# A selective-scan layer on one core: another order for the shared PSUM bank and SP's transfers, a later softplus part on VectorE, three slots for C's rows, diagonals in 4 KB runs

## The chip, the cores and the metric

One core of one Trainium2 chip. The metric is the device time of one launch of the whole program in microseconds (us). The kernel before took 33336.7 us, the median of 3 runs (33336.26 to 33353.55).

## What is computed

Two layers over `x`, 32 images of 96 channels and 56x56 pixels, all in float32. Layer 0 is a ConvNeXt block (7x7 depthwise convolution, layer norm over channels, a 96-384-96 MLP with GELU, a residual). Layer 1 normalises each image, applies SiLU, cuts the image into windows of 8x8 pixels and runs a selective state-space block on each window of 64 tokens:

```
xz = ln(h) @ in_proj_w;  xc, z = split(xz)                  # 192 channels each
xc = silu(conv3x3_depthwise(xc) + conv_b)
xs = [rows, columns, rows reversed, columns reversed]       # 4 directions k
dts, Bs, Cs = x_proj_w[k] @ xs[k]                           # 6, 16 and 16 rows
delta = softplus(dt_w[k] @ dts + dt_b[k])
state = state * exp(delta * A) + (delta * u) * B            # 192 channels x 16 states, 64 steps
y     = sum over states of state * C   (+ D * u)
out   = h + (ln(sum of the four y) * silu(z)) @ out_proj_w;   x + alpha * out
```

## The kernel before, in words

Layer 0 runs first and leaves two tensors in DRAM, `act_d` and `base_d`. The change touches layer 1 only. Layer 1 works on tiles of 8 windows, 512 tokens (`TOK`); there are 196 tiles (`NT`).

**Steps.** A tile has 48 steps (`STEPS1`), 24 for each of two directions f (rows, columns; the reversed ones are the halves h = 1 of the same f). A step s is half a unit: 32 channels J (`PHASE_J`), one half h (`PHASE_H`), 4 of the 8 windows. For step p:
- PE writes 32 small matmuls into PSUM `dbu[p % 2]` (L1096): (delta * u) times B. The B rows stand as diagonals in `dg`, the transposed delta * u in `du_t`. It waits for scan p - 2, which frees the buffer.
- ScalarE writes exp(delta * A) into `state` (`decays`, L1314), four steps ahead (`AHEAD`). For an even step it waits until the slot of `state` (six slots) was summed.
- VectorE scans (L1542), in place in `state`.
- After every odd step GpSimd multiplies the unit, 128x2048, by the rows of C in `cc` (L1021), and six steps after (`LAG`) PE sums it into `yb` (L1114). ScalarE copies `yb` out (`y_bank`, at the steps in `S_YE`).

**Order within a step.** Each engine has one instruction stream, `body(b)`, written step by step. At step p PE issues the inputs of step p + 1, then the sum, then `front(b, p)`: whatever stands in the tables for p. VectorE at step p does the parts that are due and then scan p. ScalarE and GpSimd are the same. So every table entry fixes a place in four streams.

**The shared bank.** One PSUM bank, `pp`, serves 23 matmul products a tile in turn, in the order of the list `PP`; PE waits before each until the one before was read (`free_bank`). The entries: `cen`, `var` (layer norm of the next tile, L1141, L1145), `xin0/1`, `cv0/1` (convolution), `xd0/1` (dt, B, C rows), `b0/1` (B columns), `d00` to `d12` (transposes of delta * u, L1193, at the steps of `DUT`), `yf0/1`, `ymean`, `yvar` (norm of y), `yout` (output projection, L1223), `z0/1` (gate). The steps are S_CEN, S_VAR, S_YMEAN and so on; VectorE reads `yout` at S_OUT (L1576), subtracts the mean at S_TAKEN (L1564).

**Softplus.** Six chains a tile (`CHAINS`, starting steps 6, 12, 18, 33, 37, 43). From its step c on: PE makes `sp_p` (L1187) at c, ScalarE abs, relu, exp at c, square and log at c + 1 (L1390, L1394), power at c + 2 (L1398); VectorE multiplies at c + 3 (`small_part`, L1546, L_TIMES) and adds at c + 4 (`step_size`, L1555, L_STEP); GpSimd multiplies by u at c + 4 (`times_u`, L1035 and L1037, L_U); PE transposes at `DUT`. The gate's SiLU (`gate_silu`, L1356, with a table load before and after) stands at step S_ZSILU on ScalarE, between log and power of the chain that starts at 37.

**SP's queue** issues every transfer of layer 1, in the order written in its `body`: steps out and back in (`steps_out` L861, `both_halves` L870: `dd` to `dlx` to `dl`), B's rows out (L899) and in as diagonals (L913), C's rows out (L879) and in (`c_rows`, L892, 4 transfers of 256 KB), the rows of the convolution (L850), output stores (L839, 8 a tile) and the loads of `xa` from `act_d` (L812) and `base_d` (L821). Input, base and output share one buffer, `xa`/`res`: `load_act` waits until all 8 stores of the tile have landed, PE's `center_x` (step S_CEN) waits for it.

Of the kernel before, what the change touches and what calls it, by code (L numbers as in the profile page):

```python
# [5 lines left out]
F32 = mybir.dt.float32  # L6
# [554 lines left out]
L_SQUARE, L_LOG, L_POWER, L_TIMES, L_STEP, L_U = 1, 1, 2, 3, 4, 4  # L561
S_ZSILU = 38
S_BT = {6: 1, 35: 0}

DIAG_ROWS = 16
DIAG_PITCH = 512
DIAG_PAD = 256

S_YE = [11, 15, 20, 21, 27, 30]
AHEAD, LAG = 4, 6  # L570
# [3 lines left out]
def layer1(nc, ln_g, ln_b, in_w, conv_w, conv_b, xproj_w, dt_w, dt_b, A_logs, Ds, on_g, on_b, out_w, alpha,  # L574
           act_d, base_d, cd, out, NT):
    ctx = ExitStack()
    with ctx:
# [166 lines left out]
        def chains_at(b, p, lag):  # L744
# [6 lines left out]
            return due  # L751

        def in_order(ap, f):

            return ap if f == 0 else turned(ap)

        with nc.Block() as block:

            @block.sync
            def _(sp):  # L760
# [112 lines left out]
                def c_out(b, f):  # L873

                    sp.wait_ge(pp_read, uses_before(b, f"xd{f}") + 1)
                    for h in range(2):
                        top = JB * h + ROW_C
                        for k in range(2):
                            sp.dma_start(cd[f, h].rearrange("s (v k) g m t -> k (g m) (s v) t", k=2)[k],  # L879
                                         halves(xd[top:top + NS, f, :])[:, k, :].rearrange("n (q t) -> n q t", t=WPX)  # L880
                                         ).then_inc(cd_in[f], 16)

                def c_rows(T, f, h):

                    phase = T * 2 + f
                    if h == 0:
                        sp.wait_ge(cd_in[f], T * CDS + CDS)
                    if later(phase):
                        sp.wait_ge(hc_done, phase * UPP + (LAST_STEP[h] // 2 + 1 - UPP))
                    for g in range(NG):  # L890
                        src = cd[f, h].rearrange("s w g m t -> g (s w) (m t)")[g]
                        sp.dma_start(cc[JC * g:JC * g + JC, h, :, :].rearrange("p s (w x) -> p (s w) x", w=WPS),  # L892
                                     src.unsqueeze(0).broadcast_to([JC, TW, MG * WPX])).then_inc(cc_in[h], 16)

                def b_rows_out(T, f):

                    sp.wait_ge(pp_read, picked_by(T, f) + 1)
                    spots = dgx[:, DIAG_PAD:DIAG_PAD + 128 * DIAG_PITCH].rearrange("k (p x) -> p k x", x=DIAG_PITCH)
                    sp.dma_start(spots[:, :, 0:NS], b_s[:]).then_inc(dg_out, 16)  # L899

                def diagonals(T, f, h):

                    phase = T * 2 + f
                    if later(phase):
                        sp.wait_ge(dbu_ready, phase * (SPP * INPUTS) + (LAST_STEP[h] + 2 - SPP) * INPUTS)
                    sp.wait_ge(dg_out, phase * 16 + 16)
                    wide = DIAG_ROWS * NS
                    for q in range(128 // DIAG_ROWS):
                        first = DIAG_PAD + q * DIAG_ROWS * DIAG_PITCH
                        lines = dgx[4 * h:4 * h + 4, first:first + DIAG_ROWS * (DIAG_PITCH - NS)].rearrange(  # L910
                            "k (r x) -> r k x", x=DIAG_PITCH - NS)
                        col = q * DIAG_ROWS % TQ * NS
                        sp.dma_start(dg[DIAG_ROWS * q:DIAG_ROWS * q + DIAG_ROWS, h, :, col:col + wide],  # L913
                                     lines[:, :, 0:wide]).then_inc(dg_in[h], 16)

                def body(b):
                    if has(b):
# [9 lines left out]
                    if has(b):  # L927
                        steps_out(b, 1, 1)
                        both_halves(b, 1, 1)
                        diagonals(b, 1, 0)  # L930
                        c_rows(b, 1, 0)
                        steps_out(b, 1, 2)
                        diagonals(b, 1, 1)
                        both_halves(b, 1, 2)
                        c_rows(b, 1, 1)
                    if has(b + 1):
                        c_out(b, 0)
                        c_out(b, 1)
                        b_rows_out(b + 1, 0)
                        steps_out(b + 1, 0, 0)  # L940
                        both_halves(b + 1, 0, 0)
                        steps_out(b + 1, 0, 1)
                        both_halves(b + 1, 0, 1)
                    if has(b - 1):
                        store(b, 0)
                    if has(b + 1):
                        diagonals(b + 1, 0, 0)
                        c_rows(b + 1, 0, 0)
                    if has(b - 1):
# [12 lines left out]
                load_act(0)
# [11 lines left out]
            def _(pool):  # L974
# [38 lines left out]
                def times_c(b, p):  # L1013
# [49 lines left out]
            def _(pe):  # L1063
# [12 lines left out]
                def inputs(T, p, e):  # L1076
# [11 lines left out]
                    for k in range(2):  # L1088
                        for v in range(2):
                            its = slice(JB * v + TQ * e, JB * v + TQ * e + TQ)  # L1090
                            for g in range(NG):
                                dst = dbu[p % 2][JC * g:JC * g + JC, TOK * v + 256 * k:TOK * v + 256 * k + 256].rearrange(
                                    "p (m t) -> p m t", t=WPX)
                                col = 128 * (2 * k + s) + JB * h + JC * (J % 2)
                                by_time = dg[its, h, 2 * k + s, :].rearrange("p (t n) -> p t n", n=NS)
                                last = nc.tensor.matmul(dst.rearrange("p m t -> p t m"), du_t[its, j, col:col + JC],  # L1096
                                                        by_time[:, :, MG * g:MG * g + MG], start=True, stop=True)
                                if k == 1:
# [191 lines left out]
            def _(act):  # L1290
# [151 lines left out]
                def b_rows(T, f):  # L1442
# [197 lines left out]
```

## Time and profile before

| | |
|---|---|
| time, median of 3 runs | 33336.7 us |
| time of the profiled execution | 33388.57 us |
| its span | 33386.7 us |
| granted TensorE clock, mean | 0.905 |
| busy: PE, VectorE, ScalarE, GpSimd | 81%, 77%, 74%, 70% of the span |
| DMA queue of SP | 50.1% of 16 engines |

The span is that of the program on the core, the time of the execution lies 1.9 us above it. The profiled execution is 0.16% slower than the median of the runs. Busy shares are averages over two layers; layer 1 begins at about 2970 us.

### The profile page before, as it was taken

Reading aid. Unit: us, or ns where it says so; the run is one execution under the profiler, and the core shown is the slowest. Engines: PE = TensorE matmul, PEld = TensorE weight load, DVE = VectorE, ACT = ScalarE, POOL = GpSimd, SP = SyncE. Lnnn points to the kernel's source line nnn. Section 1 sums busy time; section 2 is a strip of 40 time slices with the busy share of each in tenths; the row PEclk is TensorE's granted clock in tenths of the full one; section 3 lists DMA queues with packets and bytes.
Section 4 is the critical chain, followed back from the end, with each engine's and each line's share of the span. In section 5 each row is a group of like instructions: output and inputs, shape, how many; then the busy total and the mean of one; then the engine's idle time right before and its main releaser. Section 6 shows DMA issues by size and latency. Waiting matters only on the chain.

```text
span 33386.7 us, 960940 instructions
## 1 busy us (share of the span) xinstructions
PE 27060.0 (81%) x392014; PEld 10115.3 (30%) x392014; DVE 25712.6 (77%) x17727; ACT 24598.6 (74%) x38218; POOL 23438.5 (70%) x6232
## 2 busy tenths in 40 slices
PE   9998878788887878778787777888787877878787
PEld 2332333333333333323233333333332333333232
DVE  7886777777777777777777777777777777777777
ACT  4554777777777777777777777777777777777777
POOL 0000777777777777777777777777777777777777
PEclk9998889998898988898898888889898898889889
DMA  3333555555555555555555555555555555555554
GB/s 84 91 88 78 108 105 110 104 108 105 107 107 107 108 105 107 104 107 107 106 108 105 108 104 108 106 107 106 107 108 104 109 104 107 106 106 107 106 109 97
DMA packets 5791314, 3476.98 MB, mean 104 GB/s; under 512 B 3903361, under 2 KB 5107713, under 8 KB 5766337
## 3 DMA queue, kind: packets, MB, share of 16 engines
q1 hardware_dynamic: 5779408, 3345.25, 50.1%
q8 instruction: 3286, 53.84, 0.7%
q0 software_dynamic: 8560, 77.41, 0.7%
q14 instruction: 60, 0.48, 0.0%
HBM read 2736.75 MB, written 472.59 MB: 96 GB/s over the span
## 4 chain that ended last, share of the span: by engine, by line
PE 37%; ACT 20%; SPq 10%; issue 8%; DVE 7%; DMA 7%; POOL 0%; ACTq 0%; DVEq 0%; POOLq 0%
PE dbu L1096 15%; PE yb L1114 7%; DVE state L1542 6%; ACT state L1314 6%; SPq L913 4%; DMA xa<-act_d 3%; SPq L839 3%; DMA dlx<-dd 3%; PE sp_p L1187 3%; PE pp L1160 3%; SPq L870 2%; PE pp L1193 2%; ACT xd L1367 2%; ACT sp_a L1383 2%; ACT sp_y L1386 1%
## 5 line engine op out<-in xcount | busy, mean ns | idle before, releaser
L1021 POOL TENSOR_TENSOR state<-state,cc 128x2048 f32<-128x2048 f32 x4704 | 21334.8, 4546 | 6680.5 <-DVE state L1542 5712.0
L1542 DVE TENSOR_TENSOR_SCAN state<-state,dbu 128x1024 f32<-128x1024 f32 x9408 | 21049.1, 2273 | 3149.5 <-PE dbu L1096 3115.5
L1096 PE MATMUL dbu<-dg,du_t 64*32 64x256 f32 x301056 | 11240.0, 411 | 2777.6 <-DVE state L1542 2631.3
L1314 ACT ACTIVATE state<-dl,a_neg 128x512 f32<-128x512 f32 x18816 | 12267.2, 711 | 1580.6 <-PE yb L1119 984.7
L1096 PEld LDWEIGHTS dbu<-dg,du_t 64*32 64x32 f32 x301056 | 5152.4, 112 | 10038.7 <-issue 9097.7
L1114 PE MATMUL yb<-state,mask 128*32 128x512 f32 x37632 | 5691.9, 680 | 6.2 <-POOL state L1021 5.2
L1546 DVE SCALAR_TENSOR_TENSOR sp_p<-sp_p,sp_y 128x512 f32<-128x512 f32 x1176 | 822.9, 700 | 3508.7 <-ACT sp_p L1398 3508.7
L1193 PE MATMUL pp<-ident,dd 128*128 128x128 f32 x4704 | 932.3, 330 | 2055.3 <-DVE xa L1576 1385.3
L233 POOL DMA_DIRECT2D act_d<-acted x32 | 16.2, 507 | 3069.7 <-DVE mixed L504 2781.2
L449 DVE SCALAR_TENSOR_TENSOR acc<-image,cw_v,acc 96x432 f32<-96x432 f32 (+2 forms) x2912 | 1687.4, 647 | 0.0
L266 PE MATMUL conv_p<-shifted,cw 128*32 128x424 f32 (+3 forms) x12096 | 1608.3, 531 | 0.4 <-DVE b1g L418 0.4
L1383 ACT ACTIVATE sp_a<-sp_p 128x512 f32<-128x512 f32 x1176 | 703.0, 598 | 1186.4 <-PE sp_p L1187 1181.7
L1114 PEld LDWEIGHTS yb<-state,mask 128*32 128x32 f32 x37632 | 783.2, 114 | 2358.6 <-issue 2067.2
L1187 PE MATMUL sp_p<-xd,dt_l 128*128 128x512 f32 x2352 | 1418.5, 688 | 3.0 <-DVE dd L1555 1.6
L1193 PEld LDWEIGHTS pp<-ident,dd 128*128 128x128 f32 x4704 | 592.1, 162 | 2581.1 <-DVE xa L1576 1478.6
L1406 ACT ACTIVATE du_t<-pp 128x512 f32<-128x512 f32 x1176 | 686.1, 583 | 725.7 <-PE pp L1193 725.7
L1416 ACT ACTIVATE ye<-yb 128x512 f32<-128x512 f32 x1176 | 687.5, 585 | 494.7 <-PE yb L1114 494.7
L1160 PE MATMUL pp<-xs,cw 96*32 96x448 f32 (+1 forms) x7056 | 1006.1, 562 | 13.3 <-DMA xs<-ye 9.7
L1037 POOL TENSOR_TENSOR dd<-dd,u 128x512 f32<-128x512 f32 x588 | 904.2, 1538 | 0.0
L1141 PE MATMUL pp<-xa,center 96*96 96x512 f32 x392 | 344.2, 975 | 667.3 <-DMA xa<-act_d 667.3
L1422 ACT ACTIVATE yf<-pp 128x512 f32<-128x512 f32 (+1 forms) x392 | 233.0, 595 | 884.8 <-PE pp L1202 877.5
L1390 ACT ACTIVATE sp_a<-sp_y,log_bias 128x512 f32<-128x512 f32 x1176 | 849.7, 723 | 31.8
(169 smaller groups left out, 24359.9 us busy)
## 6 DMA issues: line engine op xcount, KB each, us to landing
dl<-dlx SPq DMA_DIRECT2D x4704, 256.0 KB, 4.7
cc<-cd SPq DMA_DIRECT2D x3136, 256.0 KB, 6.0
dg<-dgx SPq DMA_DIRECT2D x6272, 64.0 KB, 3.4
dlx<-dd SPq DMA_DIRECT2D x1176, 252.0 KB, 3.5
shifted<-in_x SPq DMA_DIRECT2D x384, 392.0 KB, 12.6
xs<-ye SPq DMA_DIRECT2D x1176, 112.0 KB, 3.3
xs<-ye SPq DMA_DIRECT2D x588, 128.0 KB, 3.2
image<-in_x SPq DMA_DIRECT2D x32, 1176.0 KB, 24.3
```

What stands on the lines that cost most here:

```text
L266: last = nc.tensor.matmul(dst[:, :, lo:hi], cw[:, cb * PCOLS + w, :], src.rearrange("p (i j) -> p i j", j=W)[:, :, lo + e:hi + e], start=t ...
L449: nc.vector.scalar_tensor_tensor(dst, src, weight, dst, ALU.mult, ALU.add).then_inc(tap_done, 1)
L913: sp.dma_start(dg[DIAG_ROWS * q:DIAG_ROWS * q + DIAG_ROWS, h, :, col:col + wide], lines[:, :, 0:wide]).then_inc(dg_in[h], 16)
L1021: nc.gpsimd.tensor_tensor(its, its, cc[:, h, :, :].rearrange("p s x -> p (s x)"), ALU.mult).then_inc(hc_done, 1)
L1096: last = nc.tensor.matmul(dst.rearrange("p m t -> p t m"), du_t[its, j, col:col + JC], by_time[:, :, MG * g:MG * g + MG], start=True, stop ...
L1114: last = nc.tensor.matmul(bank[JC * m:JC * m + JC, :].rearrange("p (k q t) -> p k q t", k=2, t=WPX), mask[:], src[:, ::-1, ::-1, ::-1] if ...
L1160: last = nc.tensor.matmul(windows(pp[32 * q:32 * q + 32, :])[:, :, :, a:c], cw[:, 3 * cb + d, :], windows(xs[:, 2 * (cb % 3) + cb // 3, :] ...
L1187: nc.tensor.matmul(sp_p[:], dt_l[:, f, j, :], xd[:, f, :], start=True, stop=True).then_inc(sp_due, 1)
L1193: last = nc.tensor.transpose(pp[:, 128 * blk:128 * blk + 128], block_of(dd[:, 1, :], blk), ident[:])
L1314: nc.scalar.activation(state[:, slot, :, m * WPX:m * WPX + WPX].rearrange("p (q k) t -> p q k t", k=2), by_place(dl[:, J // 2, 2 * h + J % ...
L1383: nc.scalar.activation(sp_a[:], sp_p[:], ACT.Abs)
L1542: nc.vector.tensor_tensor_scan(its, its, dbu[p % 2][:], 0.0, ALU.mult, ALU.add).then_inc(scan_done, 1)
```

## The change

- The list `PP` and the step tables of layer 1 get other values (below). VectorE's `small_part` moves from c + 3 to c + 4, in front of `step_size`; GpSimd's `times_u` from c + 4 to c + 5. The gate's SiLU moves from step 38 to 42, the output from 39/41 to 42/43, the transposes `d00` and `d01` from 40 and 46 to 44 and 47, `cen` from 4 to 2, B's columns of f = 0 from 35 to 38, the mean's subtraction from 28 to 27, the first chain of a tile from 6 to 3.
- SP issues its transfers in another order, and B's rows go out in two transfers in place of one.
- `cc` gets three slots: one for h = 0 of each direction, one for h = 1. C's rows lie in DRAM in the order of the windows, go out in 2 transfers for each f in place of 4, and GpSimd puts windows and states in step by its access pattern.
- The diagonals' scratch `dgx` has rows of 4 KB with a pitch of 4160 bytes, so a partition is filled by one run of 4 KB in place of four of 1 KB; PE reads `dg` with one more dimension.

```diff
-CD = (2, 2, 2, WPS, NG, MG, WPX)
+CD = (2, 2, TW, NG, MG, WPX)
...
-PP = [("cen", 1), ("b1", 0), ("var", 1), ("d02", 0), ("xin0", 1), ("xin1", 1), ("d10", 0), ("yf1", -1), ("d11", 0),
-      ("cv0", 1), ("cv1", 1), ("ymean", -1), ("d12", 0), ("yvar", -1), ("xd0", 1), ("xd1", 1), ("b0", 1),
-      ("yout", -1), ("d00", 1), ("z0", 1), ("z1", 1), ("d01", 1), ("yf0", 0)]
-S_CEN, S_VAR, S_NORM = 4, 7, 9
+PP = [("cen", 1), ("b1", 0), ("var", 1), ("d02", 0), ("xin0", 1), ("xin1", 1), ("d10", 0), ("yf1", -1), ("d11", 0), ("cv0", 1), ("cv1", 1), ("ymean", -1), ("d12", 0), ("yvar", -1), ("xd0", 1), ("xd1", 1), ("b0", 1), ("yout", -1), ("z0", 1), ("d00", 1), ("z1", 1), ("yf0", 0), ("d01", 1)]
+S_CEN, S_VAR, S_NORM = 2, 7, 9
 S_YF, S_YMEAN, S_TAKEN, S_YSQ, S_YVAR, S_SCALED, S_AFFINE, S_GATED, S_YOUT, S_OUT = (
-    {19: (-1, 1), 47: (0, 0)}, 26, 28, 28, 30, 32, [32, 32], 35, 39, 41)
-S_XIN, S_CONV, S_SILU, S_XD, S_Z = [10, 13], [22, 25], 26, [32, 34], [43, 44]
+    {19: (-1, 1), 47: (0, 0)}, 26, 27, 28, 30, 32, [32, 31], 35, 42, 43)
+S_XIN, S_CONV, S_SILU, S_XD, S_Z = [10, 13], [22, 24], 25, [32, 34], [43, 45]
-CHAINS = [(6, 1, 0), (12, 1, 1), (18, 1, 2), (33, 0, 0), (37, 0, 1), (43, 0, 2)]
-DUT = {8: (0, 0, 2), 14: (0, 1, 0), 20: (0, 1, 1), 28: (0, 1, 2), 40: (1, 0, 0), 46: (1, 0, 1)}
-L_SQUARE, L_LOG, L_POWER, L_TIMES, L_STEP, L_U = 1, 1, 2, 3, 4, 4
-S_ZSILU = 38
-S_BT = {6: 1, 35: 0}
+CHAINS = [(3, 1, 0), (12, 1, 1), (18, 1, 2), (33, 0, 0), (37, 0, 1), (44, 0, 2)]
+DUT = {8: (0, 0, 2), 16: (0, 1, 0), 20: (0, 1, 1), 27: (0, 1, 2), 44: (1, 0, 0), 47: (1, 0, 1)}
+L_SQUARE, L_LOG, L_POWER, L_TIMES, L_STEP, L_U = 1, 1, 2, 4, 4, 5
+S_ZSILU = 42
+S_BT = {6: 1, 38: 0}
...
-S_YE = [11, 15, 20, 21, 27, 30]
+S_YE = [11, 15, 19, 20, 27, 31]
...
+                def slot_of_c(f, h): return 2 if h else f
...
                 def c_rows(T, f, h):
+                    before = phase - (1 if h else 2)
...
+                        sp.wait_ge(hc_done, before * UPP + (LAST_STEP[h] // 2 + 1))
...
                 def diagonals(T, f, h):
+                        lines = bass.AP(dgx.tensor, (128 * h + DIAG_ROWS * q) * DIAG_PITCH,
+                                        [[DIAG_WIDE, DIAG_ROWS], [1, DIAG_WIDE]])
...
                 def body(b):
                     c_rows(b, 0, 1); load_base(b)
                     c_rows(b, 1, 0); b_rows_out(b, 1); steps_out(b, 1, 0); both_halves(b, 1, 0)
                     shift_rows(b)
                     diagonals(b, 1, 0); steps_out(b, 1, 1); both_halves(b, 1, 1)
                     steps_out(b, 1, 2); diagonals(b, 1, 1); both_halves(b, 1, 2); c_rows(b, 1, 1)
                     c_out(b, 0); c_rows(b + 1, 0, 0); steps_out(b + 1, 0, 0); both_halves(b + 1, 0, 0)
                     c_out(b, 1); b_rows_out(b + 1, 0)
                     steps_out(b + 1, 0, 1); diagonals(b + 1, 0, 0); both_halves(b + 1, 0, 1)
                     store(b, 0); store(b, 1); diagonals(b + 1, 0, 1)
                     load_act(b + 2); steps_out(b + 1, 0, 2); both_halves(b + 1, 0, 2)
...
-                    its = state[:, slot, :, :].rearrange("p w x -> p (w x)")
-                    nc.gpsimd.tensor_tensor(its, its, cc[:, h, :, :].rearrange("p s x -> p (s x)"),
+                    its = state[:, slot, :, :].rearrange("p (q k) x -> p k q x", k=2)
+                    nc.gpsimd.tensor_tensor(its, its, cc[:, slot_of_c(f, h), :, :].rearrange("p (k q) x -> p k q x", k=2),
                                             ALU.mult).then_inc(hc_done, 1)
```

The body of SP stands above with its calls alone, several to a line and without their conditions. `c_rows` waits so except for f = 1, h = 0 of a tile in the loop. In the order before, `load_act` stood last in the stream, behind `diagonals(b + 1, 0, 1)`, `steps_out(b + 1, 0, 2)` and `both_halves(b + 1, 0, 2)`, and the two stores had `diagonals(b + 1, 0, 0)` and `c_rows(b + 1, 0, 0)` between them.

## Rows read from the trace of the kernel before

**Rows 1.** Busy us (share of the span) and instructions of each engine, whole program

```profile
PE 27060.0 (81%) x392014; PEld 10115.3 (30%) x392014; DVE 25712.6 (77%) x17727; ACT 24598.6 (74%) x38218; POOL 23438.5 (70%) x6232
```

**Rows 2.** Windows, 64 tiles: length, busy PE, PEld, DVE, ACT, POOL, clock, DMA share, GB/s

```profile
10060.00:19897.60 9837.60, 7841.85 (x122908) 2974.88 (x122888) 7536.50 (x4225) 7476.45 (x11776) 7630.24 (x1985) 0.90 0.53 106
```

**Rows 3.** Waits of VectorE, 10000 to 20000 us: total, times, longest

```profile
DVE sp_p L1546 <- ACT sp_p L1398: 1152.5, 391, 5.2
DVE state L1542 <- PE dbu L1096: 1055.4, 776, 8.6
...
DVE yf L1570 <- ACT pp L1434: 122.6, 65, 1.9
```

**Rows 4.** Waits of PE at the shared bank and for `xa`, same columns

```profile
PE pp L1193 <- DVE xa L1576: 464.2, 65, 7.1
...
PE pp L1141 <- DMA xa<-act_d: 232.1, 65, 7.5
```

**Rows 5.** Timeline of VectorE: start us, duration us, instruction, count [idle before <- releaser]

```profile
15204.16 2.29 DVE L1542 TENSOR_TENSOR_SCAN state<-state,dbu 128x1024 f32<-128x1024 f32 x1 [1.71 <-PE dbu L1096]
...
15232.59 0.70 DVE L1546 SCALAR_TENSOR_TENSOR sp_p<-sp_p,sp_y 128x512 f32<-128x512 f32 x1 [3.89 <-ACT sp_p L1398]
...
15249.94 0.70 DVE L1546 SCALAR_TENSOR_TENSOR sp_p<-sp_p,sp_y 128x512 f32<-128x512 f32 x1 [5.18 <-ACT sp_p L1398]
...
15270.04 0.70 DVE L1546 SCALAR_TENSOR_TENSOR sp_p<-sp_p,sp_y 128x512 f32<-128x512 f32 x1 [2.59 <-ACT sp_p L1398]
```

**Rows 6.** Timeline of ScalarE ahead of the second of them, gate_silu first

```profile
15245.55 1.28 ACT L1356 ACT_TABLE_LOAD   x1
...
15249.22 0.69 ACT L1398 ACTIVATE sp_p<-sp_a,log_bias 128x512 f32<-128x512 f32 x1
```

**Rows 7.** Timeline of PE around the output, and at y's mean

```profile
15185.74 1.09 PE L1096 MATMUL dbu<-dg,du_t 64*32 64x256 f32 x32
...
15204.33 1.98 PE L1208 MATMUL pp<-yf,mean_y 128*128 128x512 f32 x4 [0.45 <-ACT ye L1339]
15206.24 1.09 PE L1096 MATMUL dbu<-dg,du_t 64*32 64x256 f32 x32
...
15243.99 1.96 PE L1223 MATMUL pp<-yf,out_l 128*96 128x512 f32 x4
...
15254.12 1.11 PE L1193 MATMUL pp<-ident,dd 128*128 128x128 f32 x4 [7.14 <-DVE xa L1576]
15255.16 1.96 PE L1096 MATMUL dbu<-dg,du_t 64*32 64x256 f32 x32
```

**Rows 8.** Windows of PE alone: length, busy, granted clock, DMA share, GB/s

```profile
15253.00:15262.00 9.00, 7.53 (x117) 0.73 0.64 145
15160.00:15170.00 10.00, 9.68 (x166) 1.00 0.50 107
```

**Rows 9.** Groups, 10000 to 20000 us: names, count | busy us, mean ns | idle, releasers

```profile
L1021 POOL TENSOR_TENSOR state<-state,cc 128x2048 f32<-128x2048 f32 x1562 | 7084.4, 4546 | 2245.0 <-DVE state L1542 1903.1 <-DMA cc<-cd 339.2
L1542 DVE TENSOR_TENSOR_SCAN state<-state,dbu 128x1024 f32<-128x1024 f32 x3123 | 6987.8, 2273 | 1066.2 <-PE dbu L1096 1055.4
...
L1096 PE MATMUL dbu<-dg,du_t 64*32 64x256 f32 x99924 | 3731.8, 411 | 915.1 <-DVE state L1542 865.3 <-issue 29.0 <-DMA dg<-dgx 2.2
...
L1037 POOL TENSOR_TENSOR dd<-dd,u 128x512 f32<-128x512 f32 x195 | 299.7, 1537 | 0.0
...
L1035 POOL TENSOR_TENSOR dd<-dd,u 128x512 f32<-128x512 f32 x195 | 249.6, 1280 | 0.0
```

**Rows 10.** Timeline of SP's queue at the end of the tile

```profile
15258.97 3.88 SPq L839 DMA_DIRECT2D out<-xa  x4
...
15270.11 5.09 SPq L839 DMA_DIRECT2D out<-xa  x4
15275.31 4.47 SPq L913 DMA_DIRECT2D dg<-dgx  x8
...
15285.12 0.34 SPq L812 DMA_DIRECT2D xa<-act_d  x1
```

More of the change, by code:

```diff
@@ L751, in chains_at, with slot_of_c @@
             return due
+        def slot_of_c(f, h):
+            return 2 if h else f
         def in_order(ap, f):
@@ L877, in c_out @@
                         top = JB * h + ROW_C
[L878 to L881, printed above, removed]
+                        sp.dma_start(cd[f, h].rearrange("w g m t -> (g m) w t"),
+                                     xd[top:top + NS, f, :].rearrange("n (w t) -> n w t", t=WPX)).then_inc(cd_in[f], 16)
@@ L883, in c_rows @@
                 def c_rows(T, f, h):
                     phase = T * 2 + f
+                    before = phase - (1 if h else 2)
+                    copied = T * CDS + CDS
+                    multiplied = before * UPP + (LAST_STEP[h] // 2 + 1)
                     if h == 0:
-                        sp.wait_ge(cd_in[f], T * CDS + CDS)
-                    if later(phase):
-                        sp.wait_ge(hc_done, phase * UPP + (LAST_STEP[h] // 2 + 1 - UPP))
+                        sp.wait_ge(cd_in[f], copied)
@@ L890, in c_rows @@
+                    summed = (f, h) == (1, 0) and not isinstance(T, int)
+                    if not summed and not (isinstance(before, int) and before < 0):
+                        sp.wait_ge(hc_done, multiplied)
                     for g in range(NG):
-                        src = cd[f, h].rearrange("s w g m t -> g (s w) (m t)")[g]
-                        sp.dma_start(cc[JC * g:JC * g + JC, h, :, :].rearrange("p s (w x) -> p (s w) x", w=WPS),
-                                     src.unsqueeze(0).broadcast_to([JC, TW, MG * WPX])).then_inc(cc_in[h], 16)
+                        src = cd[f, h].rearrange("w g m t -> g w (m t)")[g]
+                        sp.dma_start(cc[JC * g:JC * g + JC, slot_of_c(f, h), :, :], src.unsqueeze(0).broadcast_to([JC, TW, MG * WPX])).then_inc(cc_in[h], 16)
@@ L895, in b_rows_out @@
                 def b_rows_out(T, f):
                     sp.wait_ge(pp_read, picked_by(T, f) + 1)
-                    spots = dgx[:, DIAG_PAD:DIAG_PAD + 128 * DIAG_PITCH].rearrange("k (p x) -> p k x", x=DIAG_PITCH)
-                    sp.dma_start(spots[:, :, 0:NS], b_s[:]).then_inc(dg_out, 16)
+                    for h in range(2):
+                        rows = dgx[h].rearrange("(p x) -> p x", x=DIAG_PITCH)[:, 0:DIAG_WIDE]
+                        sp.dma_start(rows.rearrange("p (k x) -> p k x", k=4)[:, :, 0:NS],
+                                     b_s[:, 4 * h:4 * h + 4, :]).then_inc(dg_out, 16)
@@ L927, in body @@
                     if has(b):
+                        diagonals(b, 1, 0)
                         steps_out(b, 1, 1)
                         both_halves(b, 1, 1)
-                        diagonals(b, 1, 0)
-                        c_rows(b, 1, 0)
                         steps_out(b, 1, 2)
@@ L937, in body @@
                         c_out(b, 0)
+                        c_rows(b + 1, 0, 0)
+                        steps_out(b + 1, 0, 0)
+                        both_halves(b + 1, 0, 0)
                         c_out(b, 1)
                         b_rows_out(b + 1, 0)
-                        steps_out(b + 1, 0, 0)
-                        both_halves(b + 1, 0, 0)
                         steps_out(b + 1, 0, 1)
+                        diagonals(b + 1, 0, 0)
                         both_halves(b + 1, 0, 1)
@@ L945, in body @@
                         store(b, 0)
[L946 to L949, printed above, removed]
                         store(b, 1)
@@ L960, in body @@
                         load_act(b + 2)
+                    if has(b + 1):
+                        steps_out(b + 1, 0, 2)
+                        both_halves(b + 1, 0, 2)
                 load_act(0)
@@ L1094, in inputs @@
                                 col = 128 * (2 * k + s) + JB * h + JC * (J % 2)
-                                by_time = dg[its, h, 2 * k + s, :].rearrange("p (t n) -> p t n", n=NS)
-                                last = nc.tensor.matmul(dst.rearrange("p m t -> p t m"), du_t[its, j, col:col + JC],
-                                                        by_time[:, :, MG * g:MG * g + MG], start=True, stop=True)
+                                block = slice((2 * k + s) * DIAG_ROWS * NS, (2 * k + s + 1) * DIAG_ROWS * NS)
+                                by_time = dg[its, h, :, block].rearrange("p q (t n) -> p q t n", n=NS)
+                                last = nc.tensor.matmul(dst.rearrange("p m (q t) -> p q t m", t=DIAG_ROWS),
+                                                        du_t[its, j, col:col + JC],
+                                                        by_time[:, :, :, MG * g:MG * g + MG], start=True, stop=True)
                                 if k == 1:
```

30 lines of the change are left out of this document (12 added, 18 removed).

## The prediction

> **What bounds the kernel now.** I read the busy shares first: no engine is full, the highest is PE with 81% [rows 1]. So the time is made of waits, and the question is which of them stand on the path. Next the windows: 64 tiles take 9837.6 us, 153.7 us a tile, in which VectorE works 117.8, ScalarE 116.8 and GpSimd 119.2 us [rows 2]. The 196 tiles make 30,130 of the span's 33,387 us; the rest is layer 0 and what starts and ends the pipeline, and the change leaves it alone.
>
> All four engines are tied to VectorE's scan: PE may write the inputs of step p + 2 only after scan p, ScalarE's slots come free through PE's sums, and GpSimd follows every second scan. So I follow VectorE. Its idle 35.9 us a tile are nearly all in three waits [rows 3], over the 65.2 tiles of that stretch (391 chains, six to a tile): 17.7 us for ScalarE's power (1152.5 / 65.2; 2.95 us each), 16.2 us for PE's inputs, 1.9 us for the variance of y. The reader is to see in the timeline that the power is waited for in front of a scan: 3.89, 5.18 and 2.59 us at steps 36, 40 and 46 of one tile [rows 5]. PE has waits of its own: 7.1 us a tile for VectorE's read of the output and 3.6 us for `xa` [rows 4], and 13.3 us for scans (865.3 / 65.2) [rows 9].
>
> **The change, part by part**, in us of VectorE's path per tile. A scan is 2.27 [rows 9]; I count 2.2 to 2.3 a step.
>
> 1. *`small_part` one step later, gate's SiLU from step 38 to 42.* VectorE asks for the power one scan, 2.27 us, later. Of the three long waits 3.89 leaves 1.6 and 2.59 leaves 0.3. 5.18 would leave 2.9, but there the SiLU with its two table loads stood between log and power, 15249.22 - 15245.55 = 3.67 us [rows 6], and it is moved away: 0. The other three are 17.7 - 11.7 = 6.0 together, 2.0 each, under 2.27: 0. Left are 1.9; as the ring gets faster and ScalarE works 116.8 of what remains, I take 2.5. Gone: 15.2. The instructions themselves (0.70 us, and the addition) are not fewer. `times_u` one step later is hidden: the transposes stand three steps or more behind it, and the nearest, d11 at step 20 after the product at 17, has three scans (6.8 us) for 4.55 + 1.54 us of GpSimd [rows 9]; without that cover PE would wait 1 to 2 us.
> 2. *`yout` at 42, read at 43, nothing of the bank between them but `z0` at 43.* PE's 7.1 us wait goes, in which it cooled: the inputs after it took 1.96 us instead of 1.09 [rows 7], at a granted clock of 0.73 against 1.00 [rows 8], so partly at the lower of the two levels. VectorE now asks for the output sooner: PE issues 1.09 + 1.96 us after scan 41 [rows 7], a scan is 2.2: wait 0.9, new.
> 3. *Mean subtracted at 27, not 28.* The mean's product ended at 15204.33 + 1.98 = 15206.31 [rows 7], and scan 27, in front of which it is now wanted, began at 15204.16 [rows 5]: a new wait of 2.2, taken as 2.3. It lets the squares start earlier: the 1.9 for the variance becomes 1.
> 4. *`cen` at 2, `load_act` ahead of two other groups.* The 3.6 us [rows 4] hang on SP's run at the tile's end: stores 3.88 and 5.09, diagonals 4.47, then the load issued at 15285.12, 5.2 us behind the end of those diagonals at 15279.78 [rows 10]. In the new order the load needs no `steps_out` landing; it is issued some 5 us sooner against the stores, but is wanted two steps (4.5 us) earlier, and the stores are no longer parted by diagonals and C rows. I take 1.5 left of the 3.6.
> 5. *C's rows in three slots, fewer transfers.* GpSimd waits 339.2 / 65.2 = 5.2 us a tile for them [rows 9], but PE sums six steps after a scan, so this delays nothing on the path: 0. The slot of h = 1 is still single.
> 6. *Diagonals in 4 KB runs.* PE waited 2.2 us in 10,000 for them [rows 9]: 0. Their issue on SP is 8 instructions in 4.47 us [rows 10]; bounds are no change and half of it, I take none. The second transfer of B's rows is one more issue. The extra dimension of PE's reads: no row shows a cost for it, bounded by 0 and by the 0.4 us by which a step's inputs could lag unseen; I take 0.
> 7. *GpSimd's product by windows.* Runs of 256 elements in two operands. Bounds: 0, as now (4546 ns), and the rate of the other rearranged product, 1537 ns for 512 elements against 1280 for the plain one [rows 9], +20%. The latter has runs of eight; one of 256 is far nearer to plain. I take 0, and name what covers it: GpSimd is free 34.5 us a tile.
>
> What PE costs VectorE, 16.2 us now, falls but doesn't vanish. Four or five groups of inputs a tile run at 1.96 us because PE had stood still before; with the long waits gone some three of these, each with a sum behind it, save about 0.87 twice: 5. Item 4 saves 2.1. Against that, PE's dense places get no rest any more: the seven steps from 15185.74 to 15206.24 took PE 20.5 us with its own waits [rows 7], while seven scans with one softplus part are 16.8. The floor is some 6 us of such places, the ceiling today's 16.2; I take 12, nearer to the ceiling, since every alternation between the two engines costs a hand-over.
>
> Sum: 117.8 busy + 2.5 (power) + 0.9 (output) + 2.3 (mean) + 1 (variance) + 12 (PE, with `xa`) = 136.5 us a tile, 17.2 less than now. Times 196: 3,370 us. Against the profiled execution (33,388.6) that is 30,020; against the median of the runs, which lies 52 us below it, 29,970.
>
> **Rivals.**
>
> *A. PE takes up what ScalarE gives.* For it: in the first three waits PE was at work, so only the three late ones, where PE stood still as well, pay: 11.7 - 1.9 = 9.8, less 0.9 and 2.3 for the new waits: 6.6 a tile, 1,290 us: 32,050. Against it: 13.3 + 7.1 us of PE's waits end with a VectorE instruction, so PE has room. 17%.
>
> *B. SP's run at the tile's end makes `xa` late.* From PE's inputs of step 43 on: diagonals, 1.9 us for the steps' return, all eight stores (9), diagonals again (4.5), then the load. If the stores in one run stall as a few did (5.09 for four against 3.88), `xa` comes 6 us later than I take, and all engines stand: 142.5 a tile, 31,140. 10%.
>
> *C. GpSimd becomes the bound: slower.* Place: the product of item 7. It decides at 4.55 + (153.7 - 119.2) / 24 = 5.98 us an instruction. If both operands go at L1037's rate, 1537 / 512 = 3.0 ns an element, it is 6.15 us: 119.2 + 24 x 1.6 = 157.6, with some 5 us of idle 162: +1,650 us, 35,000. Against it: 257 ns is all that 64 runs of eight cost in L1037. 7%.
> The Trainium skill (GPSIMD Engine Reference, section 7, Performance pitfalls for Q7 kernels) says that many small read commands cost about 102 cycles each that don't overlap; if each run were such a command, 16 runs at the 1.2 GHz that it names would add an estimated 1.36 us, and GpSimd would need 151.8 us a tile. By that rule, L1037's 64 runs would have to cost over 5 us more than the plain product, and they cost 0.26: here the trace speaks against it.
>
> *D. The shift does nothing.* ScalarE is tied to the sums, so the wait could follow the read by a step and stay: 33,330. Against it: the SiLU's 3.67 us do stand in the gap. 4%.
>
> *E. Everything fits.* PE at its floor: 117.8 + 2.5 + 0.9 + 2.3 + 1 + 6 = 130.5 or less, below 28,900. 7%.
>
> **How the numbers follow.** Forecast 55%, A 17%, B 10%, C 7%, D 4%, E 7%. The range reaches from E's edge, 28,900, to above A, 32,400; C, D and E, 18%, lie outside. About 0.2% (67 us) is what a measurement of this kernel can tell from no change. Faster: forecast, A, B, E: 0.89. Same: D, 0.04. Slower: C, 0.07.
>
> **What would show it.** Right: VectorE's waits for the power near 2.5 us a tile, a wait of 2 us before the mean's subtraction, PE's 7.1 us wait gone, its mean clock above 0.90, GpSimd's product still 4546 ns, the scans' wait for PE near 12 us. Wrong: that wait above 16 (A), `xa` above 4 us (B), a product above 5 us (C), the power's wait still near 17 (D).

## The result and the profile after

| | before | after |
|---|---|---|
| median | 33345.12 us (4 runs) | 29573.95 us (4 runs, 29491.87 to 29602.63) |
| span of the profiled execution | 33386.7 us | 29490.2 us |
| granted TensorE clock, mean | 0.905 | 0.971 |
| a tile of layer 1 | 153.7 us | 133.5 us |

The ratio is 0.8864, with a 95% interval of 0.8845 to 0.8882. The forecast was 29,970 us, 1.3% above the median; the range was 28,900 to 32,400. The difference of the medians, 3,771 us, is 19.2 us for each of the 196 tiles; 17.2 were forecast.

The busy time of the engines, the answer to [rows 1], has hardly changed, but for PE, whose 27,060 us became 25,833: its instructions are as many and take less time each.

```profile
PE 25833.0 (88%) x392014; PEld 9922.9 (34%) x392014; DVE 25708.4 (87%) x17727; ACT 24557.8 (83%) x38218; POOL 23404.7 (79%) x6232
```

Over 10,000 us of layer 1 (length; busy PE, PEld, VectorE, ScalarE, GpSimd; granted clock; DMA share and GB/s), against [rows 2]:

```profile
10000.00:20000.00 10000.00, 8705.75 (x143806) 3405.39 (x143802) 8819.16 (x4944) 8734.98 (x13783) 8914.46 (x2323) 0.97 0.61 122
```

The starts of the scans give 133.5 us a tile, 74.9 tiles in this stretch. VectorE is busy 8819.16 / 74.9 = 117.7 us a tile, as before (117.8), so its idle time fell from 35.9 to 15.8 us. The waits of the same stretch (total us, times, longest), against [rows 3] and [rows 4]:

```profile
PE dbu L1099 <- DVE state L1546: 770.3, 861, 2.0
DVE state L1546 <- PE dbu L1099: 741.4, 836, 8.2
...
POOL dd L1037 <- PE pp L1197: 335.6, 75, 7.6
...
DVE yf L1568 <- PE pp L1212: 121.2, 75, 1.7
...
DVE xa L1580 <- PE pp L1227: 89.2, 75, 3.9
DVE dd L1559 <- DVE sp_p L1550: 87.7, 444, 0.2
...
DVE xc L1563 <- ACT pp L1331: 73.5, 29, 6.6
...
DVE sp_p L1550 <- ACT sp_p L1402: 31.5, 75, 0.4
DVE yf L1574 <- ACT pp L1438: 30.1, 75, 0.7
PE pp L1145 <- DMA xa<-act_d: 28.1, 34, 1.9
```

The waits for the power are 31.5 us here, against 1152.5. In the whole program they are 142.9 us against 3508.7, and four rows of its groups (line, engine, operation, shapes, count | busy us, mean ns | idle ahead of it) say what took their place:

```profile
L1023 POOL TENSOR_TENSOR state<-state,cc 128x2048 f32<-128x2048 f32 x4704 | 21316.5, 4552 | 1902.7 <-DVE state L1546 1243.0
L1546 DVE TENSOR_TENSOR_SCAN state<-state,dbu 128x1024 f32<-128x1024 f32 x9408 | 20927.0, 2269 | 1931.1 <-PE dbu L1099 1923.2
...
L1559 DVE TENSOR_TENSOR dd<-sp_p,sp_r 128x512 f32<-128x512 f32 x1176 | 813.3, 692 | 236.9 <-DVE sp_p L1550 227.5
...
L1550 DVE SCALAR_TENSOR_TENSOR sp_p<-sp_p,sp_y 128x512 f32<-128x512 f32 x1176 | 797.4, 678 | 142.9 <-ACT sp_p L1402 142.9
```

The 142.9 us lie ahead of 1176 instructions, 0.7 us a tile over the whole program. In the steady stretch they come to 31.5 us, 0.4 a tile. The addition behind the product with the power (`step_size`, L1559) now has an idle time of its own, 236.9 us. The product by windows takes 4552 ns against 4546, the scan 2269 against 2273.

VectorE's timeline over one tile shows the same (start, duration, instruction, count, idle ahead of it). The reader is to see three things: the softplus pair at 15044.56 and 15045.43 has no wait for the power any more; the mean's subtraction at 15006.90 and the output's read at 15051.59 have waits that were not there before; and within a pair the second instruction stands idle 0.20 us.

```profile
15006.90 1.28 DVE L1568 TENSOR_TENSOR yf<-yf,pp 128x512 f32<-128x512 f32 x2 [1.61 <-PE pp L1212]
...
15034.33 0.70 DVE L1550 SCALAR_TENSOR_TENSOR sp_p<-sp_p,sp_y 128x512 f32<-128x512 f32 x1 [0.42 <-ACT sp_p L1402]
15035.23 0.69 DVE L1559 TENSOR_TENSOR dd<-sp_p,sp_r 128x512 f32<-128x512 f32 x1 [0.19 <-DVE sp_p L1550]
...
15044.56 0.67 DVE L1550 SCALAR_TENSOR_TENSOR sp_p<-sp_p,sp_y 128x512 f32<-128x512 f32 x1
15045.43 0.69 DVE L1559 TENSOR_TENSOR dd<-sp_p,sp_r 128x512 f32<-128x512 f32 x1 [0.20 <-DVE sp_p L1550]
...
15051.59 0.75 DVE L1580 SCALAR_TENSOR_TENSOR xa<-pp,alp,xa 96x512 f32<-96x512 f32 x1 [1.10 <-PE pp L1227]
```

SP's queue at the end of the tile, against [rows 10] (same columns). All eight stores stand in one run of 8.08 us, and the load of `xa` now comes before the steps of the third chain.

```profile
15049.89 4.18 SPq L916 DMA_DIRECT2D dg<-dgx  x8
15054.27 1.74 SPq L872 DMA_DIRECT2D dl<-dlx  x4
15056.75 8.08 SPq L841 DMA_DIRECT2D out<-xa  x8
15064.94 3.71 SPq L916 DMA_DIRECT2D dg<-dgx  x8
15068.94 1.29 SPq L814 DMA_DIRECT2D xa<-act_d  x1
15070.34 0.55 SPq L863 DMA_DIRECT2D dlx<-dd  x1
15073.78 1.75 SPq L872 DMA_DIRECT2D dl<-dlx  x4
```

### The profile page after: what moved, and what is told of

The parts are those of the page before. It is cut to its first block, busy times and chain, and to the rows that moved or that the text cites. A ratio compares the mean times of both kernels' runs of the same rounds, so it can differ in the third digit from the quotient of the medians.

```text
span 29490.2 us, 960909 instructions
## 1 busy us (share of the span) xinstructions
PE 25833.0 (88%) x392014; PEld 9922.9 (34%) x392014; DVE 25708.4 (87%) x17727; ACT 24557.8 (83%) x38218; POOL 23404.7 (79%) x6232
## 4 chain that ended last, share of the span: by engine, by line
PE 31%; issue 14%; ACT 13%; DVE 12%; SPq 8%; POOL 7%; DMA 4%; DVEq 0%; ACTq 0%; POOLq 0%
PE dbu L1099 14%; DVE state L1546 11%; POOL state L1023 6%; PE yb L1118 5%; ACT state L1318 5%; PE pp L1164 3%; SPq L916 3%; SPq L841 3%; DMA cc<-cd 3%; ACT xd L1371 1%; PE sp_p L1191 1%; PE pp L1219 1%; PE pp L1212 1%; SPq L872 1%; ACT yf L1443 1%
## 5 line engine op out<-in xcount | busy, mean ns | idle before, releaser
L1023 POOL TENSOR_TENSOR state<-state,cc 128x2048 f32<-128x2048 f32 x4704 | 21316.5, 4552 | 1902.7 <-DVE state L1546 1243.0
L1546 DVE TENSOR_TENSOR_SCAN state<-state,dbu 128x1024 f32<-128x1024 f32 x9408 | 20927.0, 2269 | 1931.1 <-PE dbu L1099 1923.2
L1099 PE MATMUL dbu<-dg,du_t 64*32 64x256 f32 x301056 | 10726.6, 391 | 2426.1 <-DVE state L1546 2029.0
L1118 PE MATMUL yb<-state,mask 128*32 128x512 f32 x37632 | 5304.9, 632 | 52.1 <-issue 46.5
L233 POOL DMA_DIRECT2D act_d<-acted x32 | 16.2, 507 | 3072.7 <-DVE mixed L504 2783.9
L1037 POOL TENSOR_TENSOR dd<-dd,u 128x512 f32<-128x512 f32 x588 | 750.9, 1277 | 977.5 <-PE pp L1197 874.7
L1197 PE MATMUL pp<-ident,dd 128*128 128x128 f32 x4704 | 784.3, 290 | 729.0 <-ACT yf L1426 260.0
L1191 PE MATMUL sp_p<-xd,dt_l 128*128 128x512 f32 x2352 | 1326.3, 646 | 6.7 <-DVE dd L1559 5.2
L1559 DVE TENSOR_TENSOR dd<-sp_p,sp_r 128x512 f32<-128x512 f32 x1176 | 813.3, 692 | 236.9 <-DVE sp_p L1550 227.5
L1197 PEld LDWEIGHTS pp<-ident,dd 128*128 128x128 f32 x4704 | 522.3, 143 | 1409.4 <-issue 588.1
L1039 POOL TENSOR_TENSOR dd<-dd,u 128x512 f32<-128x512 f32 x588 | 905.0, 1539 | 54.3 <-PE pp L1197 54.3
L1550 DVE SCALAR_TENSOR_TENSOR sp_p<-sp_p,sp_y 128x512 f32<-128x512 f32 x1176 | 797.4, 678 | 142.9 <-ACT sp_p L1402 142.9
L1402 ACT ACTIVATE sp_p<-sp_a,log_bias 128x512 f32<-128x512 f32 x1176 | 813.7, 692 | 38.4
```

The lines of the kernel that those rows point to most:

```text
L1023: nc.gpsimd.tensor_tensor(its, its, cc[:, slot_of_c(f, h), :, :].rearrange("p (k q) x -> p k q x", k=2), ALU.mult).then_inc(hc_done, 1)
L1039: nc.gpsimd.tensor_tensor(windows(dd[:, 1, :]), windows(dd[:, 0, :]), turned(u[:, j, :]), ALU.mult).then_inc(hd_done, 1)
L1099: last = nc.tensor.matmul(dst.rearrange("p m (q t) -> p q t m", t=DIAG_ROWS), du_t[its, j, col:col + JC], by_time[:, :, :, MG * g:MG * g + ...
L1118: last = nc.tensor.matmul(bank[JC * m:JC * m + JC, :].rearrange("p (k q t) -> p k q t", k=2, t=WPX), mask[:], src[:, ::-1, ::-1, ::-1] if ...
L1191: nc.tensor.matmul(sp_p[:], dt_l[:, f, j, :], xd[:, f, :], start=True, stop=True).then_inc(sp_due, 1)
L1197: last = nc.tensor.transpose(pp[:, 128 * blk:128 * blk + 128], block_of(dd[:, 1, :], blk), ident[:])
```

## The experiments

Each kernel was compared with the kernel before in the same session. A tile's share is the difference of the medians over 196; where a part of the changed kernel is undone, it is the difference from that kernel's 29573.95 us. The first four share one set of runs of the kernel before, 33347.43 us.

### The softplus part alone, the SiLU alone, both

```diff
-L_SQUARE, L_LOG, L_POWER, L_TIMES, L_STEP, L_U = 1, 1, 2, 3, 4, 4
+L_SQUARE, L_LOG, L_POWER, L_TIMES, L_STEP, L_U = 1, 1, 2, 4, 4, 5
```

> The kernel before with small_part at c+4 and times_u at c+5 alone. My theory (waits for the power are on the path): three short waits go (6.0 us a tile), three long ones lose 2.27 each (6.8), PE takes back 2 to 4: 9 to 11 us a tile, ratio 0.935 to 0.948. Rival A (PE takes up what ScalarE gives): only the three late ones pay, 4 to 5 us a tile, ratio 0.970 to 0.977. Rival D (the wait follows): 1.00, waits for the power still 17 us a tile.

31482.89 us, ratio 0.9445 (0.9424 to 0.9465): 9.5 us a tile. Both numbers lie within my theory's ranges; rivals A and D fall. The power's waits in the same stretch, 69.7 tiles, are 4.2 us a tile:

```profile
DVE sp_p L1546 <- ACT sp_p L1398: 290.9, 210, 3.0
```

```diff
-S_ZSILU = 38
+S_ZSILU = 42
```

> The kernel before with the gate's SiLU at step 42 alone. My theory: the wait of 5.2 us at step 40 loses the SiLU's 3.67 us, all on the path: ratio 0.978. Rival: the SiLU then delays the chain that starts at 43 by as much: the wait at 46 grows from 2.6 to over 5, ratio 0.99 to 1.00.

32518.72 us, ratio 0.9741 (0.9724 to 0.9759): 4.2 us a tile. The ratio lies just below my theory's 0.978 and outside the rival's range, but the rival's mechanism is there as well, though smaller than the over 5 us that it asked for. In VectorE's timeline of this kernel the chain that starts at 37 waits 1.53 us instead of 5.18, and the one that starts at 43 waits 4.38 instead of 2.59 [rows 5]:

```profile
15067.38 0.70 DVE L1546 SCALAR_TENSOR_TENSOR sp_p<-sp_p,sp_y 128x512 f32<-128x512 f32 x1 [3.89 <-ACT sp_p L1398]
...
15081.06 0.70 DVE L1546 SCALAR_TENSOR_TENSOR sp_p<-sp_p,sp_y 128x512 f32<-128x512 f32 x1 [1.53 <-ACT sp_p L1398]
...
15102.51 0.70 DVE L1546 SCALAR_TENSOR_TENSOR sp_p<-sp_p,sp_y 128x512 f32<-128x512 f32 x1 [4.38 <-ACT sp_p L1398]
```

The waits for the power fell by only 17.7 - 1051.2 / 67.1 = 2.0 us a tile; most of the rest came from PE, whose inputs were waited for 13.7 us (919.9 / 67.1) in place of 16.2. Beside it PE's mean clock rose from 0.905 to 0.927; whether the clock is the cause was not separated.

Both edits, with the two diffs above:

> The kernel before with both edits to softplus and SiLU. My theory: 15.2 us of power waits go, PE takes back 2 to 4: 11 to 13 us a tile, ratio 0.922 to 0.935; waits for the power near 2.5 us a tile. Rival A: 6.6 us a tile, ratio 0.96; scans' wait for PE above 20 us a tile.

30963.66 us, ratio 0.9285 (0.9267 to 0.9302): 12.2 us a tile, within the expected 11 to 13 and 1.6 less than the two alone add up to. The waits of this kernel in the same stretch, 70.9 tiles:

```profile
DVE state L1542 <- PE dbu L1096: 1180.5, 851, 9.0
...
PE pp L1141 <- DMA xa<-act_d: 353.9, 71, 7.6
...
PE dbu L1096 <- DMA dg<-dgx: 197.4, 120, 3.3
...
DVE sp_p L1546 <- ACT sp_p L1398: 160.1, 142, 1.3
...
PE pp L1193 <- DVE xa L1576: 104.1, 71, 1.9
```

The power is waited for 160.1 / 70.9 = 2.3 us, as forecast (2.5). A row that was next to nothing before is new: PE waits for the diagonals, 197.4 / 70.9 = 2.8 us a tile. The prediction had costed them at nothing on 2.2 us in 10,000 [rows 9]. Only these two edits differ here, so stalls that they took away had covered the diagonals. And PE's wait for VectorE's read of the output, 7.1 us a tile before [rows 4], is 104.1 / 70.9 = 1.5 us here, although no step of the output was moved.

### The tables alone, the transfers alone

All new tables and the new bank order (the first half of the diff), with SP's order, C's rows and diagonals as before:

> All new step tables and the new order of the shared bank, with SP's order, C's rows and the diagonals as before. My theory: cen at step 2 with the load still last on SP: the wait for xa grows from 3.6 to about 9 us, so of 19 us a tile some 10 are left, ratio 0.93 to 0.95. Rival (SP's order does not matter): the ratio of the whole change, 0.886.

32445.12 us, ratio 0.9722 (0.9706 to 0.9739): 4.6 us a tile. That is outside the expected 0.93 to 0.95, and less than the softplus part and the SiLU alone bring (12.2), though it contains both. The rival falls too. The wait for `xa` came out as expected, the rest of the cost did not. The waits (67.3 tiles):

```profile
PE pp L1139 <- DMA xa<-act_d: 639.6, 68, 13.5
POOL dd L1033 <- PE pp L1191: 404.8, 67, 7.3
...
PE dbu L1094 <- DMA dg<-dgx: 229.5, 76, 5.9
...
DVE xa L1574 <- PE pp L1221: 179.9, 67, 3.9
```

`xa` costs PE 639.6 / 67.3 = 9.5 us a tile, the expected 9, and the averaged starts of the scans show VectorE 10.4 us idle ahead of step 4. PE waits 3.4 us for diagonals and VectorE 2.7 for the output. Here B's columns of f = 0 come three steps later as well, so not all of the 3.4 us need come from the stalls that are gone.

The other half, SP's new order, the three slots, the 4 KB runs and the product by windows, with the old tables. The kernel before of this and the next three experiments is 33365.72 us:

> SP's new order, three slots for C's rows, 4 KB diagonals and the product by windows, with all step tables as before. My theory (these parts only cover what the tables uncover): the wait for xa of 3.6 us a tile goes, the power's 17.7 us stay: 1 to 4 us a tile, ratio 0.975 to 0.993. Rival (the transfers carry their own third of the gain, 3.8 us and more): below 0.96.

32677.01 us, ratio 0.9795 (0.9774 to 0.9817): 3.5 us a tile, within my theory. The waits for the power are still there, and `xa` has no row among the waits:

```profile
DVE sp_p L1552 <- ACT sp_p L1404: 1221.6, 402, 7.5
```

So the halves bring 4.6 and 3.5 us apart and 19.2 together: 11 us a tile belong to neither alone.

### Undoing one part of the changed kernel

Softplus part early again:

```diff
-L_SQUARE, L_LOG, L_POWER, L_TIMES, L_STEP, L_U = 1, 1, 2, 4, 4, 5
+L_SQUARE, L_LOG, L_POWER, L_TIMES, L_STEP, L_U = 1, 1, 2, 3, 4, 4
```

> The changed kernel with small_part back at c+3 and times_u back at c+4. My theory: waits for the power return by about 1 to 2.3 us a chain, 6 to 11 us a tile, ratio to the kernel before 0.93 to 0.95. Rival (the bank's and the transfers' order would have done it alone): within 1% of 0.886.

31208.89 us, ratio 0.9353 (0.9337 to 0.9368): 8.3 us a tile are lost, as expected (6 to 11), and the waits for the power are back:

```profile
DVE sp_p L1550 <- ACT sp_p L1402: 947.6, 420, 3.4
...
DVE state L1546 <- PE dbu L1099: 416.1, 368, 6.7
```

They are 13.5 us a tile (70.3 tiles) in place of 0.4, but the waits for PE's inputs are 5.9 us (416.1 / 70.3) in place of 9.9. So 4 us of what VectorE waits longer for ScalarE it waits less for PE. Together with the first experiment the part is worth 8.3 to 9.5 us from either side.

The load of `xa` behind the third chain again:

```diff
-    load_act(b + 2)
     steps_out(b + 1, 0, 2)
     both_halves(b + 1, 0, 2)
+    load_act(b + 2)
```

> The changed kernel with load_act behind steps_out and both_halves of the third chain again, last on SP, nothing else. My theory: the load is issued about 6 us later and lands behind the 4 x 256 KB of dl: the wait for xa grows from 0.4 to 7 to 10 us a tile and all engines stand for most of it, ratio 0.93 to 0.95 (5 to 8 us a tile). Rival: the other moves of SP's order count, not this one: under 2 us a tile, ratio below 0.90.

30723.69 us, ratio 0.9207 (0.9191 to 0.9222): 5.9 us a tile, within the expected 5 to 8. The ratio that the expectation gave beside it, 0.93 to 0.95, was missed: it does not fit those microseconds. Its wait, and its transfer's row (count, size, median us from issue to landing); below it stand the transfer's rows of the changed kernel and of the kernel before:

```profile
PE pp L1145 <- DMA xa<-act_d: 516.8, 71, 9.5
```
```profile
xa<-act_d SPq DMA_DIRECT2D x72, 192.0 KB, 5.5
```
```profile
xa<-act_d SPq DMA_DIRECT2D x74, 192.0 KB, 2.6
```
```profile
xa<-act_d SPq DMA_DIRECT2D x65, 192.0 KB, 5.7
```

516.8 / 71.6 = 7.2 us a tile in place of 0.4. The 6.8 us more have two sources, which together cover them. In five tiles of this kernel's timeline the load is issued 5.2 to 6.4 us behind the end of the last diagonals, in place of 0.3, and it lands in 5.5 us in place of 2.6. That it lands later because it shares the DMA engines with the four transfers of 256 KB of `both_halves` ahead of it fits, but was not tested by itself.

The diagonals in 1 KB runs again, B's rows out in one transfer, `dgx` and PE's reads as before, SP's order as in the changed kernel:

```diff
-                        lines = bass.AP(dgx.tensor, (128 * h + DIAG_ROWS * q) * DIAG_PITCH,
-                                        [[DIAG_WIDE, DIAG_ROWS], [1, DIAG_WIDE]])
+                        lines = dgx[4 * h:4 * h + 4, first:first + DIAG_ROWS * (DIAG_PITCH - NS)].rearrange(
+                            "k (r x) -> r k x", x=DIAG_PITCH - NS)
...
```

> The changed kernel with the diagonals in four runs of 1 KB and one transfer of B's rows, as before, in the new order. As predicted (diagonals at nothing): ratio 0.886 within 0.003, PE's wait for dg below 0.5 us a tile. Rival (their cover is gone in the faster ring, as the 2.8 us a tile of waits for dg in the kernel with the softplus and SiLU edits alone suggest): 1 to 3 us a tile more, ratio 0.893 to 0.905.

29585.23 us, ratio 0.8867 (0.8852 to 0.8882): no difference, and no wait for `dg`. Neither did the landing change (2.3 us with four runs, 2.2 with one, medians). The extra dimension of PE's reads costs nothing either: its matmuls of inputs take 391 ns on average with it and without it. So the longer runs brought nothing that can be measured, and the 2.8 and 3.4 us of waits above were cured by what is left of SP's half. The diagonals' earlier places in its order are the likely part: in the kernel before, with 1 KB runs as well, they land in 3.4 us (median). The third slot of C's rows, which came with the order, was not taken apart from it.

### Two things seen in the profile after, and the product

The kernel before of these four is 33470.94 us, 0.3 to 0.4% above the other sessions, so a ratio of 0.8864 there is about 0.883 here. A change this small is therefore read against the tile period too, from the starts of the scans (133.5 us in the changed kernel), and against the others of the four.

```diff
-    {19: (-1, 1), 47: (0, 0)}, 26, 27, 28, 30, 32, [32, 31], 35, 42, 43)
+    {19: (-1, 1), 47: (0, 0)}, 26, 28, 28, 30, 32, [32, 31], 35, 42, 43)
```

> The changed kernel with the mean's subtraction back at step 28. My theory: the wait of 1.6 us in front of it goes, the variance waits up to 1.3 us longer: 0.3 to 1.5 us a tile less, ratio to the kernel before 0.876 to 0.885. Rival (the norm of y is a chain of its own, and what the mean does not wait, the variance does): ratio 0.886 within 0.002 and the wait for the variance above 1.5 us a tile.

29240.54 us (29225.57 to 29300.86), ratio 0.8739 (0.8722 to 0.8755), 132.1 us a tile: faster than the changed kernel by 1.4 us a tile in the traces and 1.7 by the medians of the two sessions. The next two experiments differ from each other by this step alone, within one session, and there it brings 2.0. The ratio lies a little below the expected 0.876 to 0.885. The wait ahead of the mean's subtraction has no row any more, and that for the variance grew to 1.0 us a tile:

```profile
DVE yf L1574 <- ACT pp L1438: 73.4, 76, 1.0
```

It stays under the rival's 1.5, so the rival falls.

```diff
-27: (0, 1, 2), 44: (1, 0, 0), 47: (1, 0, 1)}
+27: (0, 1, 2), 41: (1, 0, 0), 47: (1, 0, 1)}
-("b0", 1), ("yout", -1), ("z0", 1), ("d00", 1), ("z1", 1)
+("b0", 1), ("d00", 1), ("yout", -1), ("z0", 1), ("z1", 1)
```

> The changed kernel with the transposes d00 at step 41, in front of the output in the shared bank, in place of 44. GpSimd's second product by u waits 4.5 us a tile for them. My theory: that wait goes, but GpSimd's lag is off the path: 0 to 1 us a tile, ratio 0.879 to 0.887. Rival (GpSimd's lag reaches the path, as 7% of the chain of waits on it suggests): 2 to 4 us a tile, ratio 0.860 to 0.873. Another: d00 at 41 meets a product by u that is not ready and PE waits 1 to 2 us: ratio above 0.89.

29651.96 us, ratio 0.8850 (0.8832 to 0.8869), 133.6 us a tile: nothing gained. GpSimd's wait moved and did not shorten the tile. Its rows in this kernel:

```profile
POOL state L1023 <- DVE state L1546: 681.4, 560, 10.6
POOL state L1023 <- DMA cc<-cd: 384.6, 68, 8.0
```

The 335.6 us for the transposes are gone; the waits for scans rose from 489.6 to 681.4 us and those for C's rows from 237.4 to 384.6, together 339. So GpSimd has caught up with the scans more often and the tile is no shorter: its lag is off the path.

> Both edits together. My theory: the sum of the two, ratio 0.870 to 0.884.

29252.58 us, ratio 0.8739 (0.8718 to 0.8760), with both diffs: the mean's gain and nothing on top. Against the kernel with `d00` alone it is 399 us faster, 2.0 a tile.

C's rows in the old order in DRAM and a plain product:

```diff
-its = state[:, slot, :, :].rearrange("p (q k) x -> p k q x", k=2)
+its = state[:, slot, :, :].rearrange("p w x -> p (w x)")
...
```

> The changed kernel with C's rows in DRAM in the old order, in 4 small transfers for each f in place of 2, and GpSimd's product over one plain run of 2048. As predicted (the product by windows costs nothing): 4546 ns against 4552, ratio 0.886 within 0.003. Rival: the plain product is over 2% faster, below 4460 ns, and the kernel with it.

29606.57 us, ratio 0.8841 (0.8822 to 0.8859), 133.8 us a tile: the same. GpSimd's products in it: by C, plain here (L1025); by u, rearranged (L1041, L1037 in the kernel before) and plain (L1039):

```profile
L1025 POOL TENSOR_TENSOR state<-state,cc 128x2048 f32<-128x2048 f32 x1796 | 8142.9, 4556 | 750.0 <-DVE state L1548 470.6 <-DMA cc<-cd 278.8
...
L1041 POOL TENSOR_TENSOR dd<-dd,u 128x512 f32<-128x512 f32 x225 | 347.4, 1544 | 16.5 <-PE pp L1199 16.5
...
L1039 POOL TENSOR_TENSOR dd<-dd,u 128x512 f32<-128x512 f32 x223 | 285.5, 1280 | 326.7 <-PE pp L1199 326.7
```

4556 ns plain, 4552 by windows. The rate of L1037 in the kernel before, 1537 ns against 1280, belongs to its runs of eight elements; with runs of 256 nothing of it is left. The Trainium skill (GPSIMD Engine Reference, section 7, Performance pitfalls for Q7 kernels) charges about 102 cycles for each small read command that does not overlap with the one before. The prediction had worked out an estimated 1.36 us for this product if each run were such a command. The trace decides: with 4552 ns against 4556, nothing of it is seen here.

## Why the prediction held, and where its terms were off

The bound was named rightly: waits on VectorE's path, and mainly the one for the power. Term by term, in us a tile of the changed kernel, from the rows above over 74.9 tiles:

| term of the sum | forecast | measured |
|---|---|---|
| VectorE busy | 117.8 | 117.7 |
| power | 2.5 | 0.4 |
| output | 0.9 | 1.2 |
| mean | 2.3 | 1.6 |
| variance | 1 | 0.4 |
| PE's inputs, with `xa` | 12 | 9.9 |
| second of a softplus pair | none | 1.2 |
| layer norm's read (L1563) | none | 1.0 |
| sum | 136.5 | 133.4 |

The sum is nearer than its terms. Four waits were taken too long, by 2.1, 0.7, 0.6 and 2.1 us. One was taken too short by 0.3, and two that the working did not have come to 2.2 together. That these make up for nearly half of the others is luck. Why the layer norm's read is waited for in 29 of some 75 tiles, up to 6.6 us, was not looked into.

1. *Power.* Right in kind and nearly in size: 15.2 us of waits were to go, 17.3 went. The step that the SiLU's move closes the long gap is right for the chain that starts at 37 (5.18 to 1.53); it was not foreseen that the SiLU then meets the next chain, as the kernel with it alone shows. In the changed kernel that chain starts a step later and is read two steps later, and nothing is left.
2. *Output.* The 7.1 us wait of PE for it is gone, and the new one of VectorE is 1.2. But the prediction gave the output's new steps the credit for it, and most of it belongs to item 1: the softplus part and the SiLU alone took that wait to 1.5 us, with the output where it was. What the output's move brings by itself was not run.
3. *Mean.* The new wait is there, 1.6 us. That step was a loss inside a gain: with the reading of the mean one step later the kernel is faster than the one before and the changed one.
4. *`xa`.* Here the working was weak. I took 1.5 us left and 2.1 saved; 0.4 is left, and the place of this one load is worth 5.9 us once `cen` stands at step 2. The term came out small because I compared old with new and did not ask what the new tables cost without the new order. The part that the working left out is the landing, 2.6 us in place of the 5.7 of the kernel before. Of the 14.6 us a tile that lie between the new tables alone and the whole change, this load's place and the diagonals are shown at 5.9 us and a wait of 3.4; how the rest is shared out was not separated.
5. *C's rows.* GpSimd still waits for them, 3.2 us a tile (237.4 / 74.9), and it is off the path: the kernel with `d00` moved raises that wait to 5.1 at no cost.
6. *Diagonals.* The result, nothing for the run's length, is right. The reason was not: I named no cover for the 2.2 us in 10,000. The cover was the old kernel's stalls, as the kernel with both softplus edits shows: without the new order 2.8 to 3.4 us a tile of waits for diagonals appear.
7. *Product by windows.* Right, rival C falls at 4552 ns.
8. *`times_u`.* I called it hidden with three steps to spare. PE does wait for the product in front of d11, 80.1 us in the stretch, 1.1 a tile and up to 4.1 at once, and GpSimd itself waits 4.5 us (335.6 / 74.9) for `d00`, which I had not seen: the product of the chain that starts at 37 may not overwrite `dd` before PE has transposed that of the chain that starts at 33, at step 44. The latter costs nothing, as shown; whether the former does was not tried.
9. *PE.* 9.9 against 12. I had reckoned the clock's share as 5 us in three groups; PE's busy time fell by 27,060 - 25,833 = 1,227 us, 6.3 a tile, at the same count of instructions. Whether the 2.1 us by which the term was too large come from the clock was not separated.

## What to carry to other kernels

In a ring of engines that wait for each other, cost a part against the ring as it will be: a wait that is next to nothing now (diagonals, the load of `xa`) is hidden by stalls that the same change removes, and halves that bring 4.6 and 3.5 us apart brought 19.2 together. Where a reader waits for a value, moving the reader one step later can be worth as much as a faster producer and costs one number in a table. Then ask of each moved step what it is now in front of: of the new waits here, one was cured by a single number. A transfer's place in the queue sets when it lands after its issue too: 2.6 us at one place, 5.5 at another.

## What the runs showed of the hardware

- Two VectorE instructions of which the second needs the first stand 0.20 us apart when they are neighbours (87.7 us of idle over 444 pairs); with a scan between them, as before, this is hidden. It is 1.2 us a tile.
- The load of 192 KB landed in 2.6 us (median) behind 0.5 MB of diagonals, and in 5.5 behind 1 MB of steps from the same queue.
- The granted clock rose as the stalls went: 0.905, 0.927, 0.951 and 0.971 as a mean for the kernel before, the SiLU alone, both softplus edits and the whole change, between the two levels of 1.2 and 2.4 GHz. A group of inputs behind a stall took 1.96 us, others 1.09 [rows 7].
